# One decoder layer on one core: the four indirect scatters of a step spread between GpSimd's other work

## The chip, the cores and the metric

The kernel runs on one core of one Trainium2 chip. The metric is device time in microseconds (us). The kernel before took 719.16 us, the median of 3 runs (717.37 to 719.51). One execution of it was profiled; all rows below come from that execution, and their times count from its first instruction.

## What is computed

Tokens (32 x 256) go through an embedding with a grouped causal convolution and a ReLU, then attention, then a mixture of experts, each of the last two with a layer norm ahead and a residual sum. Cut to what matters:

```python
h = relu(conv(emb_table[x]))                          # (32, 256, 128)
h = h + attn(layernorm(h), Wq, Wk, Wv, rel_pos_bias)  # 8 heads of 16
h = h + ffn(layernorm(h), gate_weight, w1, w2)
# attn: softmax(q k^T * scale + bias by clipped distance) v
# ffn: top 2 of 16 experts by x @ gate_weight.T; per expert the mean over its
# tokens of silu(x @ w1[e].T), times w2[e]; each token mixes the two results
# by the softmax of its two logits
```

An expert's result depends on all tokens that chose it. So the tower over the 32 batches has to be done, and the normalised rows sorted by expert, before the experts' means can be formed.

## The kernel before, in words

The kernel is written by hand: every engine has its own program, and semaphores order them. The tower runs in steps. In step s each engine works on several batches at once, at different stages: `at(4)` is batch s+4 (embedding and first layer norm), `at(3)` its q, k, v, `at(1)` and `at(0)` its scores and softmax, `at(-1)` the attention's output, residual sum and second norm's statistics, `at(-2)` routing, `at(-3)` the scatter of its normalised rows. Steps run from -6 to 34. Steps 4 to 27 are a hardware loop of four steps a turn on TensorE, ScalarE and GpSimd; on VectorE and SP the loop holds steps 4 to 23. The steps before and behind are written out. In the loop, `settled` (L72) puts one more semaphore increment ahead of certain instructions.

The order within an engine's step is fixed by the program; an instruction that waits holds up all that stand behind it on its engine. GpSimd's step (L740 to L798) does, in this order:

- L744 to L751: wait for the slot numbers of batch s-3, then four indirect scatters (2 choices x 2 tiles of 128 rows), each of 128 rows of 512 bytes from `xn2` to the DRAM tensor `expert_rows`.
- L755 to L761, batch s+4: wait for the moments of the first norm, then `var_eps` and the pow that gives `rstd`. VectorE's `xn` (L1043) waits for it.
- L765 to L768, batch s+3: wait for ScalarE's cast of the second bf16 part of q and k (L888), then a subtraction that gives the third part. SP's twelve loads into `stack` wait for it (L673).
- L772 to L775, batch s-2: keep a copy of the chosen experts.
- L779 to L785, batch s+1: split the row maxima into two bf16 parts. TensorE transposes them at the next step (L1222).
- L788 to L793, batch s-1: wait for the second norm's moments, then `var_eps2` and the pow for `rstd2`. VectorE's `xn2` (L995) waits for it in the next step.
- L797: the negated maxima.

VectorE's step adds bias to scores and takes row maxima (L975, sixteen times), and between them does: slot numbers of batch s-3 (`place`, L381 to L397), `xn2` of batch s-2 (L995), the rest of q and k (L1014), the statistics of the first norm (L1026, L1032), `xn` (L1043), the choice of experts (L337 to L373), the attention's normalisation and residual sum (L1054 to L1068), the second norm's statistics (L1077, L1082). Both `xn2` (L993) and the slot numbers' last stage (L396) wait for the scatters of the batch two before, whose buffers they overwrite:

```python
v.wait_ge(S["rstd2_pool"], RSTD2 * b.n + RSTD2)
wait(v, scattered[b.par], 16 * TOP_K * NT * b.half)
```

TensorE transposes `xn2` (L1235) ahead of the q and k products (L1245) and of most of a step's scores and transposes; ScalarE's exponentials and centerings (L832, L824) follow these, and the cast at L888 stands behind the fourth exponential.

Behind the tower, 144 blocks of 128 rows are read back by expert and multiplied (L598), and the results are mixed; nothing of that is touched.

Of the kernel before, what the change touches and what calls it, by code (L numbers as in the profile page):

```python
# [1 line left out]

# [13 lines left out]
NT = T // P  # L38
# [8 lines left out]
TOP_K = 2  # L47
CAP = BATCH * T + P
ZERO_ROW = E * CAP
# [22 lines left out]
def settled(eng, passed, b):  # L72

    if not isinstance(b.n, int):
        eng.sem_inc(passed, 1)
# [43 lines left out]
def tower_kernel(nc, x, emb, conv_w, wq, wk, wv, rel_bias, gate_w, w1, w2, out):  # L119
    with ExitStack() as ctx:  # L120
# [9 lines left out]
        expert_rows = nc.dram_tensor("expert_rows", (ZERO_ROW + P, D), F32)  # L130
# [74 lines left out]
        xn2 = [sb(f"xn2_{i}", [P, NT, D]) for i in range(2)]  # L205
# [10 lines left out]
        slot_i = [sb(f"slot_i{i}", [P, TOP_K * NT], I32) for i in range(2)]  # L216
# [68 lines left out]
        S = {n: sem(n) for n in names}  # L285
        tok_in = [sem(f"tok_in{i}") for i in range(2)]
        w1_loaded = [sem(f"w1_loaded{i}") for i in range(2)]
        scattered = [sem(f"scattered{i}") for i in range(2)]
# [3 lines left out]
        STAT, LN2, RSTD2, ROUTE, COUNT, SLOT = 4, 4, 2, 8, 2, 4  # L292
# [393 lines left out]
        @block.gpsimd  # L686
        def _(g):
            done = 0

            def tick(ins):  # L690
                nonlocal done
                done += 1
                ins.then_inc(S["const_pool"], 1)

            def made():
                g.wait_ge(S["const_pool"], done)

            tick(g.memset(ident[:, :], 0.0))
            tick(g.memset(identb[:, :], 0.0))
            tick(g.memset(anti[:, :], 0.0))  # L700
            tick(g.memset(group_mask[:, :], 1.0))
            made()
            diag = dict(compare_op=ALU.not_equal, fill=1.0, base=0, pattern=[[-1, P]], channel_multiplier=1)
            tick(g.affine_select(out=ident[:, :], in_=ident[:, :], **diag))
            tick(g.affine_select(out=identb[:, :], in_=identb[:, :], **diag))
            tick(g.affine_select(out=anti[:, :], in_=anti[:, :], compare_op=ALU.not_equal, fill=1.0,
                                 base=-(P - 1), pattern=[[1, P]], channel_multiplier=1))
            tick(g.affine_select(out=group_mask[:, :], in_=group_mask[:, :], compare_op=ALU.is_ge, fill=0.0,
                                 base=0, pattern=[[-GROUP, P // GROUP], [0, GROUP]], channel_multiplier=1))
            made()  # L710
            tick(g.affine_select(out=group_mask[:, :], in_=group_mask[:, :], compare_op=ALU.is_ge, fill=0.0,
                                 base=GROUP - 1, pattern=[[GROUP, P // GROUP], [0, GROUP]], channel_multiplier=-1))
            tick(g.iota(vocab_i[:, :], pattern=[[0, 1]], base=0, channel_multiplier=1))
            tick(g.iota(expert_i[:, :], pattern=[[1, E]], base=0, channel_multiplier=0))
            tick(g.memset(minus_half[:, :], -0.5))
            tick(g.memset(earlier[:, :], 1.0))
            tick(g.memset(minus_sel[:, :, :], 0.0))
            tick(g.memset(tile_mask[:, :], 1.0))
            made()
            tick(g.affine_select(out=minus_sel[:, :, :], in_=minus_sel[:, :, :], compare_op=ALU.not_equal,  # L720
                                 fill=-1.0, base=0, pattern=[[-1, H], [0, P]], channel_multiplier=1))
            tick(g.tensor_copy(vocab_f[:, :], vocab_i[:, :]))
            tick(g.tensor_copy(expert_f[:, :], expert_i[:, :]))
            tick(g.affine_select(out=earlier[:, :], in_=earlier[:, :], compare_op=ALU.is_gt, fill=0.0,
                                 base=0, pattern=[[1, P]], channel_multiplier=-1))
            tick(g.affine_select(out=tile_mask[:, :], in_=tile_mask[:, :], compare_op=ALU.is_ge, fill=0.0,
                                 base=0, pattern=[[-E, 8]], channel_multiplier=1))
            made()
            tick(g.affine_select(out=minus_sel[:, :, :], in_=minus_sel[:, :, :], compare_op=ALU.not_equal,
                                 fill=-1.0, base=-H, pattern=[[-1, H], [0, P]], channel_multiplier=1))  # L730
            tick(g.affine_select(out=tile_mask[:, :], in_=tile_mask[:, :], compare_op=ALU.is_ge, fill=0.0,
                                 base=E - 1, pattern=[[E, 8]], channel_multiplier=-1))
            tick(g.tensor_scalar(region[:, :], expert_f[:, :], float(CAP), None, ALU.mult))
            made()
            assert done == POOL_CONSTANTS

            g.wait_ge(S["const_dve"], DVE_CONSTANTS)
            g.dma_start(expert_rows[ZERO_ROW:ZERO_ROW + P, :], zeros[:, :]).then_inc(S["zero_row_out"], 16)

            def step(at):  # L740
                b = at(-3)
                if b.live:

                    g.wait_ge(S["slot_dve"], SLOT * b.n + SLOT)  # L744
                    for k in range(TOP_K):
                        for t in range(NT):
                            c = k * NT + t
                            settled(g, S["pool_passed"], b)
                            g.indirect_dma_start(expert_rows[0:ZERO_ROW, :],  # L749
                                                 bass.IndirectOffsetOnAxis(slot_i[b.par][:, c:c + 1], 0),  # L750
                                                 xn2[b.par][:, t, :], None).then_inc(scattered[b.par], 16)  # L751
                b = at(4)
                if b.live:

                    g.wait_ge(S["stat_dve"], STAT * b.n + STAT)  # L755
                    settled(g, S["pool_passed"], b)
                    g.tensor_scalar(var_eps[b.par][:, :], moments[b.par][:, :, 1], EPS, None, ALU.add).then_inc(
                        S["rstd_pool"], 1)
                    g.wait_ge(S["rstd_pool"], 2 * b.n + 1)
                    g.tensor_tensor(rstd[b.par][:, :], var_eps[b.par][:, :], minus_half[:, :], ALU.pow).then_inc(  # L760
                        S["rstd_pool"], 1)  # L761
                b = at(3)
                if b.live:

                    g.wait_ge(S["part2_done"], b.n + 1)  # L765
                    part = qk_part[b.par]
                    g.tensor_tensor(part[:, :, 2, :], qk_rest[b.par][:, :, :], part[:, :, 1, :],  # L767
                                    ALU.subtract).then_inc(S["split_pool"], 1)  # L768
                b = at(-2)
                if b.live:  # L770

                    g.wait_ge(S["route_dve"], ROUTE * b.n + ROUTE)  # L772
                    keep = chosen_all[:, :, bass.ds(NT * b.n, NT), :]
                    settled(g, S["pool_passed"], b)
                    g.tensor_copy(keep, chosen[b.par][:, :, :, :]).then_inc(S["chosen_kept"], 1)  # L775
                b = at(1)
                if b.live:

                    g.wait_ge(S["scored_dve"], NT * H * b.n + NT * H)  # L779
                    m, parts = row_max[b.par], max_parts[b.par]  # L780
                    settled(g, S["pool_passed"], b)
                    g.tensor_copy(parts[:, :, 0:H], m[:, :, :]).then_inc(S["max_split"], 1)
                    g.wait_ge(S["max_split"], 2 * b.n + 1)
                    g.tensor_tensor(parts[:, :, H:2 * H], m[:, :, :], parts[:, :, 0:H], ALU.subtract).then_inc(
                        S["max_split"], 1)  # L785
                b = at(-1)
                if b.live:
                    g.wait_ge(S["ln2_dve"], LN2 * b.n + LN2)  # L788
                    settled(g, S["pool_passed"], b)
                    g.tensor_scalar(var_eps2[:, :], moments2[:, :, 1], EPS, None, ALU.add).then_inc(S["rstd2_pool"], 1)  # L790
                    g.wait_ge(S["rstd2_pool"], RSTD2 * b.n + 1)
                    g.tensor_tensor(rstd2[:, :], var_eps2[:, :], minus_half[:, :], ALU.pow).then_inc(
                        S["rstd2_pool"], 1)  # L793
                b = at(1)
                if b.live:

                    g.tensor_scalar(minus_max[b.par][:, :, :], row_max[b.par][:, :, CENTERED_FROM:H], -1.0, None,  # L797
                                    ALU.mult).then_inc(S["minus_max_done"], 1)  # L798

            run_steps(g, step)  # L800
            finish_gpsimd(g)

# [541 lines left out]
```

## Time and profile before

| | |
|---|---|
| timed runs, median (range) | 719.16 us (717.37 to 719.51) |
| profiled execution, span | 717.1 us; the page gives no other time of it |
| PE (TensorE) busy | 606.2 us, 85% of the span |
| DVE (VectorE) busy | 526.4 us, 73% |
| ACT (ScalarE) busy | 469.8 us, 66% |
| POOL (GpSimd) busy | 296.0 us, 41% |
| four scatters a step (L749) | 128 instructions, 127.6 us |
| tower, to the last scatter's end | about 531 us |

In the profile's rows the engines are PE, PEld (weight loads), DVE, ACT, POOL and SP; a name with q behind it is an engine's queue of register and wait work. In the rows of a timeline the numbers are start (us) and duration (us; several instructions in one row are counted by xN), then engine, line, operation, what it writes and reads with shapes, and in brackets how long the engine stood idle before, and what ended that. Buffer numbers are left out, and some names are cut, so that `xn` at L995 is `xn2` of the program, and `rstd` at L792 is `rstd2`.

### The profile page before, as it was taken

How to read it: one execution, taken by the hardware profiler on the slowest of the kernel's cores; microseconds unless marked ns; L12 is line 12 of the kernel's file. 1: busy time of each engine (PE TensorE's matmuls, PEld its weight loads, DVE VectorE, ACT ScalarE, POOL GpSimd, SP SyncE). 2: the span in 40 equal slices, each digit the busy share in tenths (PEclk: the TensorE clock that was granted, in tenths of full speed). 3: DMA queues.
4: the chain of work that ended last, by engine and by line, in shares of the span. 5: the costliest groups of instructions: out<-in, count | busy, mean ns of one | idle time of the engine just before them, and what ended most of it. 6: DMA issues, size and time to landing. Idle time of an engine off the chain costs nothing.

```text
span 717.1 us, 18308 instructions
## 1 busy us (share of the span) xinstructions
PE 606.2 (85%) x4522; PEld 403.7 (56%) x4523; DVE 526.4 (73%) x2379; ACT 469.8 (66%) x1107; POOL 296.0 (41%) x508
## 2 busy tenths in 40 slices
PE   3879988888887888888778888899629999999947
PEld 2647766565675666667556666666414444444423
DVE  4367887877886886887688887888485777777775
ACT  1338877766775866677676777678816777777700
POOL 4222355554554545455455555555647730000000
PEclk9989999999998999999999999999958999999979
DMA  2443343232433233233223333231036642222108
GB/s 56 144 110 87 77 104 100 77 95 66 100 95 84 79 83 94 74 94 98 72 76 92 92 92 84 66 82 45 30 102 167 164 113 67 68 67 69 33 1 234
DMA packets 109138, 63.37 MB, mean 88 GB/s; under 512 B 14326, under 2 KB 105987, under 8 KB 109083
## 3 DMA queue, kind: packets, MB, share of 16 engines
q1 hardware_dynamic: 100594, 49.61, 27.0%
q0 software_dynamic: 6176, 12.66, 6.0%
q10 hardware_dynamic: 2313, 0.53, 0.4%
q14 instruction: 41, 0.34, 0.2%
q8 instruction: 14, 0.23, 0.1%
HBM read 23.87 MB, written 13.71 MB: 52 GB/s over the span
## 4 chain that ended last, share of the span: by engine, by line
PE 47%; DVE 21%; issue 15%; POOL 10%; DMA 2%; ACT 2%; DVEq 1%; ACTq 1%; SPq 0%; POOLq 0%
PE ps_score L598 9%; PE ps_turn L598 9%; POOL expert_rows L749 5%; DVE scored L975 5%; PE ps_turn L1153 5%; PE ps_score L1139 5%; PE ps_val L1176 4%; PE bank_b L1245 4%; POOL rstd L760 3%; PE bank_a L1201 2%; DVE xn L1043 2%; DVE largest_at L345 1%; DVE row_max L975 1%; DMA bias_t<-in_L_attn_rel_pos_bias 1%; DVE o_norm L1059 1%
## 5 line engine op out<-in xcount | busy, mean ns | idle before, releaser
L975 DVE CUSTOM_DVE_ANT_0 scored<-ps_score,arena 128x256 f32<-128x256 f32 x512 | 202.8, 414 | 39.2 <-PE ps_score L1139 21.0
L832 ACT ACTIVATE probs<-ps_turn 128x512 f32<-128x512 f32 x256 | 152.5, 601 | 94.7 <-PE ps_turn L1153 76.1
L749 POOL DMA_INDIRECT expert_rows<-xn,slot_i x128 | 127.6, 997 | 100.6 <-DVE slot_i L397 69.6
L1153 PE MATMUL ps_turn<-ident,scored 128*128 128x128 f32 x1024 | 157.8, 277 | 0.7 <-ACT probs L832 0.6
L1139 PE MATMUL ps_score<-arena 96*128 96x256 bf16 x512 | 101.3, 280 | 46.4 <-DVE row_max L975 40.7
L533 DVE TENSOR_TENSOR scored<-scored,probs 128x512 f32 x144 | 99.7, 692 | 44.8 <-ACT probs L450 44.6
L1153 PEld LDWEIGHTS ps_turn<-ident,scored 128*128 128x128 f32 x1024 | 121.1, 143 | 7.9 <-ACT probs L832 1.4
L824 ACT ACTIVATE scored<-scored,minus_max 128x256 f32<-128x256 f32 x256 | 115.4, 504 | 0.0
L1139 PEld LDWEIGHTS ps_score<-arena 96*128 96x128 bf16 x512 | 38.5, 99 | 80.2 <-DVE row_max L975 58.6
L598 PE MATMUL ps_score<-w1T,probs 128*128 x144 | 73.8, 608 | 0.2 <-issue 0.2
L598 PE MATMUL ps_turn<-w1T,probs 128*128 x144 | 72.6, 600 | 0.0
L1176 PE MATMUL ps_val<-probs,v_op 128*32 128x256 f32 x1024 | 70.2, 392 | 0.0
L450 ACT ACTIVATE probs<-ps_score 128x512 f32<-128x512 f32 x72 | 43.0, 598 | 17.0 <-PE ps_score L598 14.8
L450 ACT ACTIVATE probs<-ps_turn 128x512 f32<-128x512 f32 x72 | 43.0, 597 | 16.6 <-PE ps_turn L598 16.6
L767 POOL TENSOR_TENSOR qk_part<-arena,qk_part 128x512 bf16<-128x512 f32 x32 | 37.2, 1163 | 29.5 <-ACT qk_part L888 29.5
L1161 PE MATMUL ps_turn<-maxT,minus_sel 128*128 128x512 bf16 x128 | 49.3, 385 | 0.0
L1043 DVE TENSOR_SCALAR xn<-hres,moments,rstd 128x128 f32 (+1 forms) x64 | 20.9, 369 | 34.4 <-POOL rstd L760 34.1
L1014 DVE TENSOR_TENSOR arena<-bank_b,qk_part 128x512 f32<-128x512 f32 x32 | 22.1, 692 | 28.4 <-ACT qk_part L860 26.6
L975 DVE DVE_READ_ACCUMULATOR2_ANT row_max<- 128x1 f32 x512 | 42.5, 83 | 0.0
L1176 PEld LDWEIGHTS ps_val<-probs,v_op 128*32 128x32 f32 x1024 | 27.0, 110 | 27.4 <-issue 15.6
L432 POOL DMA_DIRECT2D arena<-in_L_ffn_w x64 | 31.9, 498 | 17.9 <-DVE gates L513 6.2
L1245 PE MATMUL bank_b<-xnT,wqkT 128*128 128x256 f32 x128 | 37.6, 421 | 1.2 <-ACT xnT L853 1.2
(219 smaller groups left out, 996.3 us busy)
## 6 DMA issues: line engine op xcount, KB each, us to landing
arena<-qk_part SPq DMA_DIRECT2D x384, 64.0 KB
probs<-expert_rows SPq DMA_DIRECT2D x72, 64.0 KB, 1.8
xnT<-expert_rows SPq DMA_DIRECT2D x72, 64.0 KB, 1.8
tok<-in_x SPq DMA_DIRECT2D x32, 128.0 KB
w_in<-in_L_ffn_w SPq DMA_DIRECT2D x32, 128.0 KB, 3.5
arena<-in_L_ffn_w POOLq DMA_DIRECT2D x64, 64.0 KB, 2.2
out<-hres SPq DMA_DIRECT2D x16, 256.0 KB, 2.7
expert_rows<-xn,slot_i POOLq DMA_INDIRECT x128
```

Source lines behind the costliest of these rows:

```text
L450: act.activation(hidden[u % 2], up_ps[u % 4][:, :], ACT.Silu).then_inc(S["silu_done"], 1)
L533: v.tensor_tensor(here, here, hidden[u % 2], ALU.add).then_inc(S["summed"], 1)
L598: pe.matmul(up_ps[u % 4][:, :], blockT[u % 4], w1T[:, bass.ds(at, F)], start=True, stop=True).then_inc(S["up_mm"], 1)
L749: g.indirect_dma_start(expert_rows[0:ZERO_ROW, :], bass.IndirectOffsetOnAxis(slot_i[b.par][:, c:c + 1], 0), xn2[b.par][:, t, :], None).the ...
L824: ins = act.activation(part, part, ACT.Identity, bias=minus_max[b.par][:, t, h - CENTERED_FROM:h - CENTERED_FROM + 1])
L832: act.activation(probs[:, h, :], ps_turn[h % 2][:, :], ACT.Exp).then_inc(S["exp_done"], 1)
L975: v.tensor_tensor_reduce(scored[:, b.par, h, t * T:(t + 1) * T], ps_score[h % 2][:, t * T:(t + 1) * T], bias[:, h, u:u + T], 1.0, LOW, ALU ...
L1139: mm = pe.matmul(ps_score[h % 2][:, t * T:(t + 1) * T], st[:, 0, h, t * P:(t + 1) * P], st[:, 1, h, :], start=True, stop=True)
L1153: mm = pe.matmul(bank[:, j * T + t * P:j * T + (t + 1) * P], scored[:, b.par, h, t * T + j * P:t * T + (j + 1) * P], ident[:, :], start=(j ...
L1161: mm = pe.matmul(bank[:, :].rearrange("p (j t) -> p j t", j=NT), minus_sel[:, h, :], maxT[b.par][:, :].unsqueeze(1).broadcast_to([P, NT, T ...
L1176: mm = pe.matmul(ps_val[VW * q:VW * (q + 1), group * T:(group + 1) * T], v_op[b.quarter][:, j, h, :], probs[:, h, j * T:(j + 1) * T], star ...
L1245: mm = pe.matmul(qk_ps[:, side * T:(side + 1) * T], wqkT[:, side, :], xnT[b.par][:, :], start=True, stop=True)
```

## The change

GpSimd's step is ordered anew. The first scatter stays where it was, with the wait for the slot numbers. The second stands behind the first norm's root, the third and fourth behind the subtraction of q and k's parts. All instructions, their operands and their semaphores are the same; some blank lines at the head of the file go too.

```diff
             def step(at):
-                b = at(-3)
-                if b.live:
-
-                    g.wait_ge(S["slot_dve"], SLOT * b.n + SLOT)
-                    for k in range(TOP_K):
-                        for t in range(NT):
-                            c = k * NT + t
-                            settled(g, S["pool_passed"], b)
-                            g.indirect_dma_start(expert_rows[0:ZERO_ROW, :],
-                                                 bass.IndirectOffsetOnAxis(slot_i[b.par][:, c:c + 1], 0),
-                                                 xn2[b.par][:, t, :], None).then_inc(scattered[b.par], 16)
+                def scatter(k, t):
+                    b = at(-3)
+                    if b.live:
+                        if k == 0 and t == 0:
+                            g.wait_ge(S["slot_dve"], SLOT * b.n + SLOT)
+                        c = k * NT + t
+                        settled(g, S["pool_passed"], b)
+                        g.indirect_dma_start(expert_rows[0:ZERO_ROW, :],
+                                             bass.IndirectOffsetOnAxis(slot_i[b.par][:, c:c + 1], 0),
+                                             xn2[b.par][:, t, :], None).then_inc(scattered[b.par], 16)
+
+                scatter(0, 0)
                 b = at(4)
...
                     g.tensor_tensor(rstd[b.par][:, :], var_eps[b.par][:, :], minus_half[:, :], ALU.pow).then_inc(
                         S["rstd_pool"], 1)
+                scatter(0, 1)
                 b = at(3)
...
                     g.tensor_tensor(part[:, :, 2, :], qk_rest[b.par][:, :, :], part[:, :, 1, :],
                                     ALU.subtract).then_inc(S["split_pool"], 1)
+                scatter(1, 0)
+                scatter(1, 1)
                 b = at(-2)
```

## Rows read from the trace of the kernel before

**Rows 1.** Waits of VectorE over the run: total us, times, longest us.
```profile
DVE xn L1043 <- POOL rstd L760: 34.1, 26, 1.5
...
DVE scored L975 <- issue: 13.6, 5, 3.4
...
DVE xn L995 <- POOL rstd L792: 8.6, 27, 1.1
```

**Rows 2.** Chain of waits: start us, us, what.
```profile
278.31 0.73 POOL rstd L760
...
517.30 2.23 DMA expert_rows<-xn,slot_i
```

**Rows 3.** Timeline of GpSimd, one step in the loop.
```profile
273.03 1.09 POOL L749 DMA_INDIRECT expert_rows<-xn,slot_i  x1 [1.93 <-DVE slot_i L397]
...
276.97 0.96 POOL L749 DMA_INDIRECT expert_rows<-xn,slot_i  x1 [0.30 <-issue]
278.00 0.22 POOL L757 TENSOR_SCALAR var_eps<-moments 128x2 f32<-128x2 f32 x1
278.31 0.72 POOL L760 TENSOR_TENSOR rstd<-var_eps,minus_half 128x2 f32<-128x2 f32 x1
279.52 1.16 POOL L767 TENSOR_TENSOR qk_part<-arena,qk_part 128x512 bf16<-128x512 f32 x1 [0.49 <-ACT qk_part L888]
281.72 0.24 POOL L775 CAST chosen_all<-chosen 128x64 f32 x1 [1.05 <-DVE mask L360]
...
284.30 0.22 POOL L790 TENSOR_SCALAR var_eps<-moments 128x2 f32<-128x2 f32 x1 [0.41 <-DVE moments L1082]
284.61 0.71 POOL L792 TENSOR_TENSOR rstd<-var_eps,minus_half 128x2 f32<-128x2 f32 x1
```

**Rows 4.** Timeline of VectorE, the same step, and behind the back edge.
```profile
270.71 0.60 DVE L995 TENSOR_SCALAR xn<-hres,moments,rstd 128x128 f32 x2 [0.18 <-POOL rstd L792]
...
272.04 0.17 DVE L397 CAST slot_i<-slot_f 128x4 int32<-128x4 f32 x1
...
275.33 0.24 DVE L1032 BATCH_NORM_AGGREGATE moments<-stats 128x2 f32<-128x6 f32 x2
...
277.36 0.25 DVE L337 MAX8 largest<-logits 128x8 f32<-128x16 f32 x2
...
279.06 0.60 DVE L1043 TENSOR_SCALAR xn<-hres,moments,rstd 128x128 f32 x2 [1.45 <-POOL rstd L760]
...
287.37 0.42 DVE L975 CUSTOM_DVE_ANT_0 scored<-ps_score,arena 128x256 f32<-128x256 f32 x1 [3.27 <-issue]
```

**Rows 5.** Timeline of ScalarE, the same step.
```profile
278.82 0.62 ACT L888 CAST qk_part<-arena 128x512 bf16<-128x512 f32 x1
```

**Rows 6.** Timeline of TensorE, the same step.
```profile
271.40 0.41 PE L1235 MATMUL bank_c<-ident,xn 128*128 128x128 f32 x2
```

**Rows 7.** Timeline of GpSimd, steps written out behind the loop.
```profile
476.75 1.16 POOL L767 TENSOR_TENSOR qk_part<-arena,qk_part 128x512 bf16<-128x512 f32 x1 [1.83 <-ACT qk_part L888]
...
480.11 0.72 POOL L792 TENSOR_TENSOR rstd<-var_eps,minus_half 128x2 f32<-128x2 f32 x1
...
507.27 0.96 POOL L749 DMA_INDIRECT expert_rows<-xn,slot_i  x1 [2.09 <-issue]
...
526.33 0.98 POOL L749 DMA_INDIRECT expert_rows<-xn,slot_i  x1 [0.36 <-DVE slot_i L397]
```

**Rows 8.** Timeline of GpSimd, a step behind a back edge.
```profile
175.10 1.17 POOL L767 TENSOR_TENSOR qk_part<-arena,qk_part 128x512 bf16<-128x512 f32 x1 [2.20 <-ACT qk_part L888]
...
178.69 0.71 POOL L792 TENSOR_TENSOR rstd<-var_eps,minus_half 128x2 f32<-128x2 f32 x1
```

**Rows 9.** Stretches of TensorE: us, PE busy (x), granted clock, DMA share, GB/s.
```profile
166.00:168.00 2.00, 2.00 (x10) 0.50 0.43 120
```

**Rows 10.** Timeline of VectorE beside GpSimd's subtraction and beside a scatter.
```profile
175.75 0.54 DVE L370 TENSOR_TENSOR before<-before,mask 128x16 bf16<-128x16 bf16 x1
...
507.75 0.16 DVE L370 TENSOR_TENSOR before<-before,mask 128x16 bf16<-128x16 bf16 x1
```

## The prediction

> **What bounds the kernel now.** I began with the waits of VectorE over the whole run [rows 1]. The reader is to see three things there. Its longest wait inside the 32 batches is for GpSimd's reciprocal root of the first layer norm: 34.1 us in 26 waits, 1.31 us each. It also waits 27 times for the reciprocal root of the second norm, 8.6 us in all. And it stands still for up to 3.4 us in rows put down to "issue"; four of these are the back edges of its loop. The chain of waits came next [rows 2]: the pow at 278.31 lies on the chain, behind GpSimd's scatters. Then I read one step in the timelines of GpSimd, VectorE, ScalarE and TensorE [rows 3 to 6].
>
> In that step the moments are ready at 275.33 + 0.24 = 275.57 [rows 4]. GpSimd is in its four scatters from 273.03 to 276.97 + 0.96 = 277.93 [rows 3], so the root is done only at 278.31 + 0.72 = 279.03. VectorE has finished its MAX8 at 277.36 + 0.25 = 277.61 and starts xn at 279.06, after 1.45 us [rows 4]. That is one cycle: slot numbers, four scatters, root, xn, the rest of VectorE's step, slot numbers; it takes the 14.6 us of a step.
>
> A second cycle is as long, and it decides this case. Second-norm xn2 (270.71) ends at 271.31, and TensorE transposes it at 271.40, 0.09 later [rows 4, 6]. From there TensorE and ScalarE work in their written order up to ScalarE's cast of the second bf16 part, which ends at 278.82 + 0.62 = 279.44 [rows 5]. GpSimd's split subtraction follows at 279.52, then the small operations behind it, and its second root ends at 284.61 + 0.71 = 285.32 [rows 3]. The next xn2 needs that root. So xn2 to cast takes 8.73 us, and subtraction to root 5.80 us.
>
> **The change part by part.** No instruction is added or removed. Each step still has four scatters, two var_eps, two roots, one subtraction, three copies and subtractions of the maxima, one kept copy.
>
> (a) The first-norm root goes ahead of three scatters. The first scatter ends at 273.03 + 1.09 = 274.12; the moments come at 275.57; var_eps 0.22, a gap of 0.09 and the pow 0.72 [rows 3] put the root at about 276.7. VectorE asks for it at 277.61. The wait of 1.45 goes, with 0.9 us of cover.
>
> (b) The second scatter goes between root and subtraction: 276.7 + 0.30 + 0.98 is 278.0. The subtraction still waits for the cast at 279.44, so 1.5 us of cover hide it, and SP's loads into the stack, which wait for the subtraction, start no later.
>
> (c) The third and fourth scatter go behind the subtraction, ahead of six small operations. Queued behind them on GpSimd are the kept copy, the split of the maxima (TensorE's transpose waits for it), the second root (xn2 waits for it) and the negated maxima. From the start of the subtraction I count: subtraction 1.16; gap 0.36 and scatter 0.98, as where a scatter follows a copy in the last steps [rows 7]; gap 0.30 and scatter 0.96; gap 0.07 as between 277.93 and 278.00 [rows 3]; kept copy 0.24; three small operations at 0.22 with 0.09 ahead of each; gap 0.09; pow 0.71. The sum is 5.80 us. Before, the same stretch was 5.80 us, because GpSimd sat idle in it waiting for VectorE. The scatters fill that idle time exactly. So the second cycle keeps its period: in an ordinary step xn is early by 1.45, but the next xn2 comes when it came before. The split of the maxima is done 4.69 after the subtraction starts, at 284.2; the pow follows 1.1 later and xn2 takes 0.60 more before TensorE can transpose it, so xn2 and not the maxima decides. Value taken: 0.0 us a step.
>
> The trace of before shows no scatter behind the subtraction inside the loop, so this has bounds. From below: the first gap could vanish, -0.36 a step. From above: a first scatter in the loop starts 0.82 us after the slot numbers are there (272.04 + 0.17 to 273.03) and lasts 1.09 [rows 3, 4]; with that price in place of 0.36 and 0.98 the stretch is 0.57 longer. I take 0.0, near the copy-then-scatter row, since nothing is waited for there either.
>
> (d) The landing of the last scatter becomes nearly due. xn2 and the slot numbers of the batch after next wait until these scatters have landed. In the chain a scatter's transfer takes 2.23 us from its start to the waiting xn2 [rows 2]. The last scatter starts 1.16 + 0.36 + 0.98 + 0.30 = 2.80 after the subtraction starts, so it has landed at 5.03; the root is due at 5.80. Cover 0.77 us; beyond it each further microsecond of landing, from the stack loads that now run beside it, is paid in every step.
>
> (e) Four steps end in VectorE's back edge, where it stands for about 3.3 us [rows 4]. This breaks the second cycle: GpSimd finishes its tail while VectorE stands. There the removed wait is kept: 1.31. Against it, VectorE now comes beside the subtraction, and an addition of two bf16 tiles beside it took 0.54 us against 0.16 without it [rows 10], 0.38 lost. Gain 0.93 x 4 = 3.7 us.
>
> (f) Two steps begin with TensorE at the lower level of its clock, granted 0.50, that is 1.2 of 2.4 GHz [rows 9]; the row is of the first, the other follows the next back edge. There the cast is late, and before, GpSimd's stretch from subtraction to root had shrunk to 178.69 + 0.71 - 175.10 = 4.30 us [rows 8], because everything it waits for was there. Now it is 5.80: +1.50 each, 3.0 us for the two.
>
> (g) In the first step after the last first-norm root, the stretch is 480.11 + 0.72 - 476.75 = 4.08 us [rows 7]. There is no root left to hurry, but the two scatters still stand behind the subtraction: +1.7 us.
>
> Sum: 25 steps carry both subtraction and first root; 4 give 3.7 us, 2 cost 3.0, 19 give 0.0, and the step behind them costs 1.7. That is +1.0 us on a span of 717.1. The median of the timed runs, 719.16, lies 2.06 above this span; with that carried over the forecast is 720.2.
>
> **A rule weighed.** Beside the subtraction, an addition of VectorE with two SBUF inputs took 0.54 us; beside the scatter at 507.27 the same addition took 0.16 us [rows 7, 10]. The Trainium skill (SBUF — State Buffer, "SBUF: two separate sides") says that a VectorE operation with two SBUF inputs and a GpSimd operation that reads SBUF exclude each other for the whole instruction. For the subtraction the trace agrees (0.54 against 0.16 us); for the scatter the row at 507.75 speaks against it. By the rule held to both, the result would be the third rival below.
>
> **The rivals.**
> 1. Slower: a scatter behind the subtraction pays the price of a first scatter in the loop, or lands late. Place: between subtraction and second root, all 19 ordinary steps; price up to 0.57 each, 10.8 us, so up to 731; at a middle 0.3 it is 726. It decides from 0.1 a step (1.9 us). For it: the 0.82 us at 273.03 and a cover of only 0.77 for the landing. Against it: 0.36 behind a copy.
> 2. Partly faster: the gaps on GpSimd close up, since its queue is no longer held by waits; at -0.36 in 19 steps 6.8 us, so 713.4. For it: the 0.36 stands where the slot numbers had only just come [rows 7], so part of it may be that wait. Against it: scatters that follow each other without a wait always keep 0.30.
> 3. Slower: a scatter locks out two-input operations of VectorE too. In the four back-edge steps one scatter of 0.96 eats the gain of 0.93: 3.9 us lost against the sum, 724. Against it: the 0.16 us beside a scatter.
> 4. Fully faster: the 34.1 us come back and nothing replaces them, 685. Against it: xn2 already waits 27 times for the second root, so there is no room for it to come later.
>
> **How the numbers follow.** Forecast 0.40, own range 717.5 to 723; rival 1 0.27, rival 2 0.17, rival 3 0.08, rival 4 0.08. What a measurement can tell from no change is 0.3%, 2.2 us: 717.0 to 721.3. The forecast puts 0.33 within it and 0.07 above; rival 2 puts 0.02 within and 0.15 below; rivals 1 and 3 are slower, rival 4 faster. So faster 0.23, same 0.35, slower 0.42. The range 712 to 731 takes in rivals 1 to 3 with the bounds of (c), and leaves out rival 4 and a little at either end.
>
> **What would show it.** Right: the wait of xn for the first root is gone nearly everywhere; the wait of xn2 for the second root grows from 0.3 to more than a microsecond in most steps; the max transpose on TensorE waits for GpSimd; GpSimd has no idle time between subtraction and second root; ordinary steps stay at 14.6 to 14.7 us. A wait of xn2 that ends with the scatters' transfer shows late landing. Wrong: steps of 13.5 us (the second root is not what ends xn2's wait), or a gap ahead of the third scatter well over 0.4 us.

## The result and the profile after

The changed kernel took 709.4 us, the median of 4 runs (708.05 to 711.31), beside 719.25 us for the kernel before (717.37 to 719.51): 0.9879 of it, 95% interval 0.9853 to 0.9904. Timed again with the experiments it was 708.49 us against 717.18, 0.9884 [0.9868, 0.99]. So it is 1.2% faster. The forecast was 720.2 us, in a range of 712 to 731. The profiled execution spans 709.6 us, 7.5 us less than before, at a mean granted clock of 0.962 against 0.960.

In the new file a line number is 18 to 23 lower: `xn2` is L977, `xn` L1025, the scatter L726, the subtraction L747, the second root L774, ScalarE's cast L870, the addition of two bf16 tiles L348. First the waits of VectorE over the run (total us, times, longest us), which answer to [rows 1]:

```profile
DVE xn L977 <- POOL rstd L774: 27.7, 23, 1.7
...
DVE scored L957 <- issue: 14.3, 5, 3.5
DVE xn L977 <- DMA expert_rows<-xn,slot_i: 10.1, 5, 2.6
...
DVE xn L1025 <- POOL rstd L739: 2.9, 3, 1.2
```

The 34.1 us of waiting for the first root are gone but for three waits. In their place `xn2` waits 27.7 us for the second root, where it was 8.6, and in five places for the scatters' transfer. The wait has moved, as forecast; what remains is how much shorter the period got, the period being the time of one step, from one `xn2` to the next. GpSimd's timeline of one ordinary step (one without VectorE's back edge, a late landing or TensorE's lower clock), to be laid beside [rows 3]:

```profile
303.88 1.09 POOL L726 DMA_INDIRECT expert_rows<-xn,slot_i  x1 [1.93 <-DVE slot_i L375]
306.61 0.22 POOL L736 TENSOR_SCALAR var_eps<-moments 128x2 f32<-128x2 f32 x1 [1.64 <-DVE moments L1014]
306.92 0.72 POOL L739 TENSOR_TENSOR rstd<-var_eps,minus_half 128x2 f32<-128x2 f32 x1
307.83 1.05 POOL L726 DMA_INDIRECT expert_rows<-xn,slot_i  x1 [0.19 <-issue]
310.36 1.16 POOL L747 TENSOR_TENSOR qk_part<-arena,qk_part 128x512 bf16<-128x512 f32 x1 [1.48 <-ACT qk_part L870]
311.69 1.07 POOL L726 DMA_INDIRECT expert_rows<-xn,slot_i  x1 [0.16 <-issue]
313.06 0.97 POOL L726 DMA_INDIRECT expert_rows<-xn,slot_i  x1 [0.30 <-issue]
314.02 0.25 POOL L757 CAST chosen_all<-chosen 128x64 f32 x1
314.21 0.21 POOL L764 CAST max_parts<-row_max 128x16 bf16<-128x16 f32 x1
314.50 0.21 POOL L766 TENSOR_TENSOR max_parts<-row_max,max_parts 128x16 bf16<-128x16 f32 x1
314.70 0.22 POOL L772 TENSOR_SCALAR var_eps<-moments 128x2 f32<-128x2 f32 x1
315.01 0.72 POOL L774 TENSOR_TENSOR rstd<-var_eps,minus_half 128x2 f32<-128x2 f32 x1
```

From the subtraction to the end of the second root it is 315.01 + 0.72 - 310.36 = 5.37 us, without an idle moment that another engine ended. The prediction counted 5.80. VectorE's timeline has the two ends of that step:

```profile
301.57 0.60 DVE L977 TENSOR_SCALAR xn<-hres,moments,rstd 128x128 f32 x2 [1.25 <-POOL rstd L774]
...
315.86 0.60 DVE L977 TENSOR_SCALAR xn<-hres,moments,rstd 128x128 f32 x2 [1.34 <-POOL rstd L774]
```

xn2 to subtraction is 310.36 - 301.57 = 8.79 us, as before (8.81); with 5.37 and the 0.13 from the root's end to xn2 that is the step of 14.29 us. Before, most ordinary steps took 14.63 to 14.79 us.

Reading the starts of xn2 in VectorE's timeline step by step in both kernels, from the second to the 28th (87.84 to 480.86 us before, 87.28 to 474.53 after), the 25 steps that carry all parts and the one behind them divide so:

| steps | change, us each | together |
|---|---|---|
| 15 ordinary | -0.38 to -0.61 | -6.8 |
| 3 early ones that end with a late landing | +0.36, +0.95, +0.68 | +2.0 |
| 4 with VectorE's back edge | -1.31, -1.25, -1.27, -1.88 | -5.7 |
| 3 behind a back edge, TensorE at its lower clock | +1.12, +1.02, +1.16 | +3.3 |
| the one behind the last first-norm root | +1.42 | +1.4 |
| sum | | -5.8 |

Another 0.6 us were won ahead of these steps and 1.2 behind them.

### The profile page after: what moved, and what is told of

Same layout as the page of the kernel before. It is cut to its first block, busy times and chain, and to the rows that moved or that the text cites. A ratio compares the mean times of both kernels' runs of the same rounds, so it can differ in the third digit from the quotient of the medians.

```text
span 709.6 us, 18308 instructions
## 1 busy us (share of the span) xinstructions
PE 606.6 (85%) x4522; PEld 399.8 (56%) x4523; DVE 524.1 (74%) x2379; ACT 469.3 (66%) x1107; POOL 298.4 (42%) x508
## 3 DMA queue, kind: packets, MB, share of 16 engines
q1 hardware_dynamic: 100594, 49.61, 27.7%
## 4 chain that ended last, share of the span: by engine, by line
PE 49%; DVE 19%; issue 12%; POOL 9%; DMA 5%; ACT 3%; SPq 1%; DVEq 1%; ACTq 1%; POOLq 0%
PE ps_score L576 9%; PE ps_turn L576 8%; PE ps_turn L1135 5%; PE ps_val L1158 5%; PE bank_b L1227 4%; PE ps_score L1121 4%; DVE scored L957 4%; POOL expert_rows L726 4%; DMA expert_rows<-xn,slot_i 2%; POOL rstd L774 2%; PE ps_turn L1143 2%; DVE xn L1025 2%; PE bank_b L1267 2%; PE bank_c L1217 2%; DVE xn L977 2%
## 5 line engine op out<-in xcount | busy, mean ns | idle before, releaser
L814 ACT ACTIVATE probs<-ps_turn 128x512 f32<-128x512 f32 x256 | 150.0, 603 | 60.2 <-PE ps_turn L1135 41.9
L726 POOL DMA_INDIRECT expert_rows<-xn,slot_i x128 | 132.3, 1034 | 94.2 <-DVE slot_i L375 69.7
L1135 PE MATMUL ps_turn<-ident,scored 128*128 128x128 f32 x1024 | 155.8, 274 | 0.7 <-ACT probs L814 0.6
L1135 PEld LDWEIGHTS ps_turn<-ident,scored 128*128 128x128 f32 x1024 | 119.1, 141 | 7.7 <-ACT probs L814 1.4
L1121 PE MATMUL ps_score<-arena 96*128 96x256 bf16 x512 | 100.3, 278 | 14.2 <-DVE row_max L957 11.3
L747 POOL TENSOR_TENSOR qk_part<-arena,qk_part 128x512 bf16<-128x512 f32 x32 | 37.1, 1158 | 51.2 <-ACT qk_part L870 51.2
L428 ACT ACTIVATE probs<-ps_turn 128x512 f32<-128x512 f32 x72 | 43.0, 597 | 15.8 <-PE ps_turn L576 15.8
L977 DVE TENSOR_SCALAR xn<-hres,moments,rstd 128x128 f32 (+1 forms) x64 | 19.3, 343 | 37.7 <-POOL rstd L774 27.7
L736 POOL TENSOR_SCALAR var_eps<-moments 128x2 f32<-128x2 f32 x32 | 7.1, 223 | 92.1 <-DVE moments L1014 92.1
L821 ACT COPY maxT<-bank_c 16x256 bf16<-16x256 bf16 x32 | 11.6, 361 | 43.6 <-PE bank_c L1204 43.5
```

Source lines behind the costliest of these rows:

```text
L428: act.activation(hidden[u % 2], up_ps[u % 4][:, :], ACT.Silu).then_inc(S["silu_done"], 1)
L726: g.indirect_dma_start(expert_rows[0:ZERO_ROW, :], bass.IndirectOffsetOnAxis(slot_i[b.par][:, c:c + 1], 0), xn2[b.par][:, t, :], None).the ...
L814: act.activation(probs[:, h, :], ps_turn[h % 2][:, :], ACT.Exp).then_inc(S["exp_done"], 1)
L1121: mm = pe.matmul(ps_score[h % 2][:, t * T:(t + 1) * T], st[:, 0, h, t * P:(t + 1) * P], st[:, 1, h, :], start=True, stop=True)
L1135: mm = pe.matmul(bank[:, j * T + t * P:j * T + (t + 1) * P], scored[:, b.par, h, t * T + j * P:t * T + (j + 1) * P], ident[:, :], start=(j ...
```

## Experiments

Six kernels differ from the changed one only in the order of GpSimd's step, or have one wait more there; three more have buffers doubled; the changed kernel ran again beside some. They tell apart what sets the period: the size of the stretch behind the subtraction, the landing of the scatters, or VectorE.

**All scatters ahead of the subtraction, the first root behind the first.**

```diff
                 scatter(0, 1)
+                scatter(1, 0)
+                scatter(1, 1)
                 b = at(3)
...
-                scatter(1, 0)
-                scatter(1, 1)
                 b = at(-2)
```

> Only the root moves: first scatter, first-norm root, the other three scatters, then the subtraction; nothing stands behind the subtraction but the small operations. Theory (in the changed kernel a step is set by the cycle from second-norm xn2 to the cast, 8.8 us, and from the subtraction to the second root, 5.35 us, of which the two scatters are 2.7): the stretch behind the subtraction falls to 2.7 to 4 us, xn2 no longer waits 1.3 us for the second root, a step takes 13.2 to 13.4 us instead of 14.2 to 14.3, and the time is about 692 us (687 to 698). The subtraction starts up to 1 us later, which the theory says costs nothing while the stretch is shorter. Rival (the gain came from the removed wait of xn alone, and what limits the step now is TensorE's own work): where the three scatters stand makes no difference, 709 us (707 to 712).

Measured: 714.55 us, 0.9964 [0.9952, 0.9975]. A miss by 22 us against the 692 expected, the largest of the study. Its ordinary steps are 14.2 to 14.5 us again: xn2 to subtraction is about 9.9 us instead of 8.8, since three scatters now stand together ahead of the subtraction, and the stretch behind it is 4.3 to 4.4 us, where 2.7 to 4 was expected. The rows of GpSimd and then of VectorE in one step:

```profile
307.92 0.96 POOL L726 DMA_INDIRECT expert_rows<-xn,slot_i  x1 [0.30 <-issue]
308.91 1.16 POOL L749 TENSOR_TENSOR qk_part<-arena,qk_part 128x512 bf16<-128x512 f32 x1
```
```profile
308.49 1.62 DVE L348 TENSOR_TENSOR before<-before,mask 128x16 bf16<-128x16 bf16 x1
...
311.75 0.25 DVE L1064 BATCH_NORM_AGGREGATE moments<-stats 128x2 f32<-128x6 f32 x2
```

The addition of two bf16 tiles, 0.16 us before [rows 10], takes 1.62 us and ends (310.11) as the subtraction does (310.07). It stands on VectorE's path to the second norm's moments (311.75), for which the second root waits. So the gain goes into a collision of VectorE with GpSimd. That it is the subtraction, standing ready behind the scatter, and not the scatter, was a guess here; a later run tests it.

**Two scatters, the first root, two scatters, the subtraction.**

```diff
                 scatter(0, 0)
+                scatter(0, 1)
                 b = at(4)
...
-                scatter(0, 1)
+                scatter(1, 0)
+                scatter(1, 1)
                 b = at(3)
...
-                scatter(1, 0)
-                scatter(1, 1)
                 b = at(-2)
```

> Two scatters, first-norm root, the other two, then the subtraction. The second scatter fills the 1.6 us in which GpSimd waited for the moments, so the subtraction starts with the cast and all four scatters are hidden ahead of it. Theory: steps of 13.2 to 13.4 us, about 692 us (686 to 698), at most 2 us faster than the order with the root behind one scatter. Rival (only the removed wait of xn counts): 709 us (707 to 712).

Measured: 683.16 us, 0.9522 [0.9509, 0.9535], about four times the gain of the change. GpSimd's timeline, and the xn2 that follows on VectorE:

```profile
304.26 0.22 POOL L737 TENSOR_SCALAR var_eps<-moments 128x2 f32<-128x2 f32 x1 [0.36 <-DVE moments L1014]
...
308.02 1.16 POOL L749 TENSOR_TENSOR qk_part<-arena,qk_part 128x512 bf16<-128x512 f32 x1 [0.23 <-ACT qk_part L870]
...
311.60 0.72 POOL L774 TENSOR_TENSOR rstd<-var_eps,minus_half 128x2 f32<-128x2 f32 x1
```
```profile
312.35 0.60 DVE L977 TENSOR_SCALAR xn<-hres,moments,rstd 128x128 f32 x2 [0.19 <-POOL rstd L774]
```

The second scatter fits into GpSimd's wait for the moments (0.36 us of it are left), the third and fourth into its wait for the cast (0.23 left); the subtraction comes 8.79 us behind xn2 as in the changed kernel, but the stretch behind it is 4.30 us instead of 5.37. The steps are 13.1 to 13.3 us. All four scatters are hidden.

**One scatter behind the subtraction instead of two.**

```diff
                 scatter(0, 1)
+                scatter(1, 0)
                 b = at(3)
...
-                scatter(1, 0)
                 scatter(1, 1)
```

> As the changed kernel, but one scatter only stands behind the subtraction instead of two. Theory: the stretch from the subtraction to the second root is 1.37 us shorter until VectorE's own second moments end the wait; steps of 13.2 to 13.5 us, 693 us (688 to 700). If a scatter behind the subtraction had no price, 709 us (707 to 712).

Measured: 687.1 us, 0.9562 [0.9544, 0.958], with steps of 13.1 to 13.3 us. GpSimd's row of the second var_eps says why:

```profile
313.17 0.23 POOL L772 TENSOR_SCALAR var_eps<-moments 128x2 f32<-128x2 f32 x1 [0.20 <-DVE moments L1064]
```

With one scatter behind the subtraction GpSimd still waits 0.20 us for VectorE's moments, so it costs nothing in an ordinary step. The second one lengthens the way from the third scatter's start to the kept copy from 1.07 to 314.02 - 311.69 = 2.33 us. Of these 1.26 us 0.20 were idle; the other 1.06 are what the changed kernel pays, and its ordinary steps are 1.05 us longer. Against the order tried just above (683.16 us), its profile shows more landing: four waits of xn2 for the transfer, 4.6 us, where that had one of 1.2. Whether this makes the 4 us between the two was not tried.

**The kept copy at the end of the step.** The five lines from `b = at(-2)` to the copy (L751 to L757) go behind the negated maxima, so one small operation leaves the stretch.

> As the changed kernel, but the kept copy of the chosen experts stands at the end of GpSimd's step, behind the second root, instead of between the scatters and the maxima. It takes 0.18 us from start to the next start. Theory (what stands between the subtraction and the second root sets the step one for one): 0.18 us less in about 20 steps, 3.6 us, so 705.8 us (704 to 708), ratio to before about 0.981 against 0.988. Rival (the second cycle is not what bounds): no change, 709.4 us.

Measured: 706.91 us, 0.9858 [0.9843, 0.9873], 2 us less than the changed kernel by the ratios (whose intervals overlap a little), with a stretch of 5.18 to 5.23 us. VectorE's waits:

```profile
DVE xn L978 <- DMA expert_rows<-xn,slot_i: 19.1, 15, 1.7
DVE xn L978 <- POOL rstd L767: 13.9, 13, 1.5
```

Now half of the waits end with the scatters' landing instead of the root: it is the next in line, and holds these steps at 14.13 to 14.18 us.

**Four buffers for xn2 and the slot numbers,** so that landing can't be late. First in the changed kernel:

```diff
-        xn2 = [sb(f"xn2_{i}", [P, NT, D]) for i in range(2)]
+        xn2 = [sb(f"xn2_{i}", [P, NT, D]) for i in range(4)]
...
-                wait(v, scattered[b.par], 16 * TOP_K * NT * b.half)
+                wait(v, scattered[b.quarter], 16 * TOP_K * NT * b.turn)
```

> The changed kernel with four buffers instead of two for xn2 and the slot numbers, and four semaphores for the landing of the scatters, so that nothing waits for scatters less than four batches old. In the profile of the changed kernel xn2 waited in four steps of the tower for the scatters' transfer (2.06, 2.63, 2.38 and 1.78 us, 8.85 in all). Theory: these four waits are late landing, an extra cost of the change; without them the second root ends the wait there too, at about 1.3 us, so the gain is 8.85 - 4 x 1.3 = 3.6 us against the changed kernel timed beside it, and no wait of xn2 for a transfer is left in the tower. Rival: the second root was as late in those steps anyway, and the time stays within 1 us of the changed kernel.

Measured: 708.19 us, 0.9877 [0.9858, 0.9895], beside 708.49 us and 0.9884 [0.9868, 0.99] for the changed kernel timed beside it:

> The changed kernel itself, as the yardstick for the three kernels timed beside it. Nothing new is expected: 0.988 of the kernel before, 707 to 711 us.

The theory of 3.6 us falls. VectorE's waits with four buffers, and with two in this second execution:

```profile
DVE xn L978 <- POOL rstd L775: 34.2, 28, 1.7
```
```profile
DVE xn L977 <- POOL rstd L774: 31.7, 26, 1.7
DVE xn L977 <- DMA expert_rows<-xn,slot_i: 2.9, 2, 1.5
```

All landing waits are gone, as they should; but with two buffers there were only two this time, of 1.53 and 1.38 us, hardly longer than the root's 1.3. The first profile had four long ones; its execution is the slowest of its four and its span 3.1 us longer. How late the landing comes in the early steps changes from one execution to another, and the equal medians say that it is no regular cost. Why the transfers were late there stays open.

Then four buffers with the kept copy at the end:

> The changed kernel with the kept copy at the end of GpSimd's step (706.9 us by itself, steps of 14.13 us) and four buffers for xn2 and the slot numbers. Theory: each 0.2 us taken out of the stretch from subtraction to second root comes back in every ordinary step once the landing no longer takes over: the 15 waits for the transfer (19.1 us) become waits for the root of about 1.07 us, so 3 us less than with the copy moved alone, 703 to 704.5 us, steps of 14.05 us. Rival: the landing took over only because nothing else was later by more than a few hundredths; then the time stays at 706 to 708.

Measured: 702.76 us, 0.9797 [0.9784, 0.9811], a little below what was expected. All 28 waits end with the root:

```profile
DVE xn L979 <- POOL rstd L768: 30.4, 28, 1.5
```

The ordinary steps are 14.00 to 14.15 us, 0.14 less than with four buffers and the copy in its place (14.18 to 14.29), for a stretch 0.15 shorter. So the stretch is paid one for one where landing does not take over. The profiled execution is the slowest of its six, 707.8 us; two steps behind back edges took 17.0 us there, in the first of them with TensorE granted 0.50 from 280 to 286 us. The medians of the two kernels with four buffers lie 5.4 us apart (708.19 and 702.76), of which 0.14 in some 20 steps makes only 2.8; where the rest comes from no profile here shows.

**The subtraction behind VectorE's addition,** in the kernel with the first root alone moved:

```diff
                     g.wait_ge(S["part2_done"], b.n + 1)
+                    c = at(-2)
+                    if c.live:
+                        g.wait_ge(S["count_dve"], COUNT * c.n + 1)
                     part = qk_part[b.par]
```

> The kernel with the first root alone moved (the other three scatters right behind it, all ahead of the subtraction) took 714.6 us; there VectorE's addition of two bf16 tiles took 1.62 us in the median, and it ended with GpSimd's subtraction, which had followed directly behind the last scatter. Here one thing is added: the subtraction waits until that addition of the same step is done. Theory: the subtraction that stands ready behind the scatter shuts the addition out and not the scatter, so the addition falls to 0.2 to 0.5 us, TensorE's rank matmul and the cycle behind it get 1.1 us or more back in most steps, steps fall from 14.3 to about 13.3, and the time to 683 to 692. Rival: the scatter itself delays the addition until its own end; then the addition stays at 0.4 us or more, the subtraction moves later by 0.1 to 0.5 and the time lies between 695 and 712. Second rival: the addition is not what stretches the step; the time stays at 714.

Measured: 686.41 us, 0.9565 [0.9549, 0.9582]. One more wait makes the kernel 28 us faster. GpSimd's rows and VectorE's:

```profile
298.37 0.96 POOL L726 DMA_INDIRECT expert_rows<-xn,slot_i  x1 [0.30 <-issue]
299.36 1.17 POOL L752 TENSOR_TENSOR qk_part<-arena,qk_part 128x512 bf16<-128x512 f32 x1
```
```profile
298.93 0.16 DVE L348 TENSOR_TENSOR before<-before,mask 128x16 bf16<-128x16 bf16 x1
...
300.03 0.75 DVE L351 TENSOR_TENSOR before<-before,mask 128x16 bf16<-128x16 bf16 x1
...
301.33 0.25 DVE L1067 BATCH_NORM_AGGREGATE moments<-stats 128x2 f32<-128x6 f32 x2
```

The addition starts 0.56 us into the scatter, as it did without the wait (0.57), and now takes 0.16 us, 0.158 in the median of 32. The subtraction still starts 0.03 us behind the scatter's end. So the scatter doesn't delay the addition; the subtraction that stands ready behind it does, since the wait ahead of the subtraction is all that is new. The collision is not gone: it falls on the next addition (L351, 0.75 us in the median against 0.16). But the moments come 1.97 us behind the subtraction's start instead of 2.84, the stretch falls to 3.2 to 3.5 us, and the ordinary steps to 13.1 to 13.5.

**One small operation more in the stretch.** The negated maxima (0.25 us) ahead of the second var_eps.

> The changed kernel with the negated maxima (0.25 us, behind the second root in the changed kernel) put ahead of the second var_eps: 0.25 to 0.33 us more between the subtraction and the end of the second root, 5.37 to about 5.65 us, which is nearer to the 5.80 us that the prediction counted. Nothing else changes in the step. Theory: that stretch and the 8.8 us from xn2 to the subtraction set the period, so ordinary steps grow by the whole 0.28 to about 14.55 us; in the 15 ordinary steps and the 4 before a back edge that is 4 to 5.5 us, 0.994 to 0.996 of the kernel before, 712.5 to 714.5 us where the changed kernel takes 708.5. Rival: the period is VectorE's own work, and the wait of xn2 merely stands in for another; then less than 1.5 us, 708 to 710.

Measured: 720.71 us, 1.0041 [1.0024, 1.0057]: slower than the kernel before, and beyond what either theory expected. GpSimd's timeline:

```profile
312.81 1.16 POOL L747 TENSOR_TENSOR qk_part<-arena,qk_part 128x512 bf16<-128x512 f32 x1 [1.48 <-ACT qk_part L870]
...
316.93 0.21 POOL L766 TENSOR_TENSOR max_parts<-row_max,max_parts 128x16 bf16<-128x16 f32 x1
317.23 0.26 POOL L771 TENSOR_SCALAR minus_max<-row_max 128x8 f32<-128x8 f32 x1
317.57 0.22 POOL L777 TENSOR_SCALAR var_eps<-moments 128x2 f32<-128x2 f32 x1
317.87 0.72 POOL L779 TENSOR_TENSOR rstd<-var_eps,minus_half 128x2 f32<-128x2 f32 x1
```

The stretch grew by 0.41 us, not 0.28, to 317.87 + 0.72 - 312.81 = 5.78: in the changed kernel var_eps starts 0.20 us behind the operation ahead of it, here 0.30 + 0.34 lie between the two. By chance this is the 5.80 us that the prediction counted, so the run shows what the prediction would have been worth with that stretch: ordinary steps of 14.61 to 14.72 us, those of the kernel before. Of the 9.2 us between the two profiled spans, 14 ordinary steps at 0.42 are 5.9. Three others are 5.6 us longer together: two steps behind back edges took 17.5 and 16.4 us where the changed kernel had 15.9 and 14.4, and the step behind the last first-norm root 16.0 against 14.1. Two early steps that were long in the changed kernel's profile give 2.0 back. In all three of the longer ones xn2 to subtraction grew (11.7, 10.6 and 10.1 us), which is not the stretch. The trace shows TensorE at the lower level of its clock there: granted 0.50 from 286 to 292 us in the first, 0.58 and 0.57 from 350 to 354 in the second, 0.50 from 470 to 472 in the third, where in the same steps of the changed kernel (286 to 292, 346 to 350, 460 to 470) it was 0.74, 0.50 and 0.91, then 1.00, and 1.00. So in this execution most of the excess over the theory goes with the lower clock; why TensorE fell to it in these steps and not in others was not tried.

**The best order with four buffers.**

> The best order so far (two scatters, first root, two scatters, subtraction; 683.2 us) with four buffers for xn2 and the slot numbers. There all scatters stand ahead of the subtraction, and only one wait for a transfer was left in its profile, at the end of the run. Theory: nothing waits for the landing in this order, so nothing is gained: 682 to 685 us, 0.951 to 0.955 of the kernel before. Rival: now and then an execution lands late there as well; then up to 2 us less and a smaller spread.

Measured: 684.44 us, 0.9534 [0.9521, 0.9548], where two buffers gave 0.9522 [0.9509, 0.9535]. Nothing is gained, as expected. The order with two scatters ahead of the first root, 683 us, stays the best version and beats both kernels.

## Why the prediction was wrong

The picture was right: two cycles of nearly equal length, the wait for the first root replaced by a wait for the second, TensorE waiting for the split of the maxima (11.1 us in 22 waits), no idle time between subtraction and second root. Wrong is the size of one term, and it stands in nearly every step. On the spans the forecast was +1.0 us and the measured change -7.5. Of the 8.5 between them, (c) makes 6.8, (e) 2.0 and the part outside the steps counted 1.8, while the late landing gives 2.0 back; (f) and (g) are off by 0.3 each way. The other 2.3 us between 720.2 and 709.4 lie in which executions were profiled: the forecast carried over that the median lies 2.06 us above the profiled span, but after the change it lies 0.2 below, since the profiled execution was the slowest of four (711.31 us).

(a), (b) Right. The first root is there at 306.92 + 0.72 = 307.64 and xn starts at 308.36, 0.7 us of cover where 0.9 was counted; the second scatter is hidden, since the subtraction still waits 1.48 us for the cast.

(c) **This step failed.** "Value taken: 0.0 us a step" rests on a stretch of 5.80 us; it is 5.37. Start by start against the count: the third scatter comes at 1.33 us instead of 1.52, so the gap behind the subtraction is 0.16 us, not 0.36. (The row that gave 0.36 [rows 7] is a gap that VectorE's slot numbers ended, as the second rival said.) That scatter lasts 1.07 instead of 0.98, which gives 0.09 back. The kept copy follows the last scatter without the 0.07, and the three small operations come 0.19, 0.29 and 0.20 us behind the one ahead, where the count had 0.33, 0.31 and 0.31. Together -0.43 us a step, beyond the bound of -0.36, which had taken only the first gap for uncertain. This is the second rival (gaps close up), which was given 0.17 and 713.4 us. Of the 19 steps that were counted as ordinary, 15 were so in this profile; three ended with a late landing, and one more began at TensorE's lower clock. The experiment with the negated maxima shows the other side: at 5.78 us the ordinary steps are those of the kernel before, and with the copy at the end and four buffers the step falls with the stretch.

The count added durations and gaps from rows in which GpSimd mostly waited for others. The trace of before gave one hint: where the kept copy does not wait, behind a back edge, it starts 1.11 us after the start of a subtraction that lasts 1.17 [rows 8]. GpSimd's timeline of before:

```profile
176.21 0.51 POOL L775 CAST chosen_all<-chosen 128x64 f32 x1
```

Operations can close up to less than their duration, and the bound from below should have allowed it for each of the six. The Trainium skill (Perfetto Trace Analysis, "GPSIMD Engine Instruction") warns of just this: spans of GpSimd don't add up, and its instructions are to be timed from start to start. The trace agrees: the copy of 0.25 us is followed after 0.19.

(d) With the shorter stretch the cover is 5.37 - 2.70 - 2.23 = 0.44 us instead of 0.77. In the first profile of the changed kernel landing took up to 3.98 us in the chain of waits instead of 2.23 [rows 2]:

```profile
114.07 3.98 DMA expert_rows<-xn,slot_i
```

Four steps of the tower ended so; with four buffers the median is the same, so it is no regular cost.

(e) The back edge gave 1.43 us a step on average instead of 0.93: 1.25 to 1.31 in three, and 1.88 in the fourth, whose step had been longer before (18.14 us against 17.6). The loss of 0.38 to the collision came, the addition beside the subtraction taking 0.52 us, but in those three it had been paid already: before, the comparison L353 lay beside the subtraction there and took 0.62 us against 0.28 after. In the changed kernel the addition takes 0.52 us in ordinary steps too (the median of 32), where VectorE waits for the second root anyway. VectorE's two rows, of before and of after:

```profile
280.21 0.62 DVE L353 TENSOR_TENSOR chosen<-expert_f,largest_at 128x32 f32<-128x32 f32 x2
```
```profile
277.26 0.28 DVE L331 TENSOR_TENSOR chosen<-expert_f,largest_at 128x32 f32<-128x32 f32 x2
...
278.77 0.52 DVE L348 TENSOR_TENSOR before<-before,mask 128x16 bf16<-128x16 bf16 x1
```

(f), (g) The mechanism was right and the size again that of the stretch. Where TensorE runs at its lower level, granted 0.50, xn2 to subtraction is 10.6 us before and after, and the stretch grew from 4.30 to 5.36: 1.06 us, not 1.50. There were three such steps instead of two; the third, which TensorE had begun at a granted 1.00 before, lost 1.58 us ahead of the subtraction and won 0.42 behind it. The step behind the last first root lost 1.42 instead of 1.7. TensorE's stretches behind the second back edge (us, PE busy, granted clock, DMA share, GB/s):

```profile
226.00:228.00 2.00, 2.00 (x7) 0.50 0.36 90
228.00:230.00 2.00, 2.00 (x22) 0.77 0.42 115
```

The fourth rival, 685 us, was given 0.08 because "there is no room" for xn2 to come later. For the change as made that holds. But other orders keep the removed wait: the four scatters go into GpSimd's waits for the moments and the cast, and 683.16 us is what this gives.

## What to carry to other kernels

Two cycles of equal length make a gain hang on tenths of a microsecond in the second one: count that one from start to start of instructions that follow each other without waiting, and carry the doubt over every gap, not only the first. Work that is moved off one cycle belongs into the waits of its engine that end latest for other reasons, here those for the moments and for the cast; moved behind the last of these waits, it is paid. A two-input operation of VectorE is to be looked at beside whatever GpSimd has ready next, not only beside what GpSimd is running.

## What was not expected of the hardware

A subtraction of GpSimd that stood ready behind an indirect scatter held up a VectorE addition of two bf16 SBUF tiles from 0.42 us ahead of its own recorded start until its end: 1.62 us in the median of 32 instead of 0.16, and 0.16 again once it was made to wait for the addition. The Trainium skill (SBUF — State Buffer, "SBUF: two separate sides") says that of two such operations the one that starts first has the shared ports for its whole length. The trace agrees that one shuts the other out to its end; by the recorded starts the addition (308.49) came first, and yet the subtraction (308.91) went ahead.

GpSimd's small operations start 0.18 to 0.20 us apart in some places though each is recorded with 0.20 to 0.25 us, and 0.29 to 0.34 in others. Those that need the result of the one ahead are among the slow ones (0.29 to 0.31), but so are the negated maxima, which need none (0.30 and 0.34); what decides it was not found.
